# Last expert layer of stream 1: results scattered to token rows block by block, four plain loads in place of sixteen gathers

**Profile.** The page is one execution under the profiler, slowest core; times in us unless marked ns, Lnnn a source line. Parts: engine busy times, 40 slices in busy tenths (PEclk is TensorE's granted clock), DMA queues, the critical chain, the costliest instruction groups (busy, mean ns, idle before and its releaser), DMA issues.

```text
span 1407.6 us, 15013 instructions
## 1 busy us (share of the span) xinstructions
PE 1099.6 (78%) x4959; PEld 698.7 (50%) x4959; DVE 886.3 (63%) x1889; ACT 615.1 (44%) x1182; POOL 280.8 (20%) x258
## 2 busy tenths in 40 slices
PE   4978657757977799787596966799999898886691
PEld 2536322334744534453384623564555547875591
DVE  6787779987468757758645898625627524452342
ACT  3433385425542267543258951372344336332240
POOL 3000113324120102130410262202000140031304
PEclk9999767778989999888899987999999799897796
DMA  8100000004510000000144410450000026366492
GB/s 319 48 0 1 0 0 1 0 1 127 167 45 1 0 1 0 0 1 1 60 147 159 127 35 8 150 175 15 1 0 0 1 81 242 135 229 202 165 335 59
DMA packets 49412, 107.04 MB, mean 76 GB/s; under 512 B 4840, under 2 KB 32368, under 8 KB 48688
## 3 DMA queue, kind: packets, MB, share of 16 engines
q1 hardware_dynamic: 44656, 92.74, 19.8%
q0 software_dynamic: 4096, 8.40, 1.9%
q10 hardware_dynamic: 576, 4.87, 0.8%
HBM read 91.24 MB, written 14.75 MB: 75 GB/s over the span
## 4 chain that ended last, share of the span: by engine, by line
PE 46%; DVE 22%; ACT 13%; issue 8%; POOL 4%; DMA 3%; another core or an unknown queue 2%; SPq 0%; DVEq 0%; POOLq 0%; ACTq 0%
PE ps L1969 6%; PE ps L1907 5%; PE ps L1688 5%; PE ps L1636 4%; PE ps L1802 4%; DVE up L1388 4%; PE ps L1877 3%; POOL slots_dram L750 2%; PE ps L1742 2%; ACT big L988 2%; DVE big L1395 2%; PE ps L1958 2%; PE ps L2007 2%; DVE cv L1192 1%
## 5 line engine op out<-in xcount | busy, mean ns | idle before, releaser
L1388 DVE TENSOR_TENSOR_SCAN up<-cv,big 128x512 f32<-128x512 f32 x128 | 152.7, 1232 | 21.6 <-ACT cv L941 17.4
L1802 PE MATMUL ps<-big,consts 128*128 128x512 f32 x256 | 152.1, 726 | 2.4 <-DVE big L1395 2.4
L730 POOL TENSOR_TENSOR big<-big,mt 128x512 f32<-128x512 f32 x64 | 85.4, 1339 | 293.7 <-ACT mt L934 159.0
L1907 PE MATMUL ps<-big,expert_ring 128*128 128x128 f32 x904 | 124.7, 286 | 23.8 <-ACT key L985 11.6
L690 POOL TENSOR_TENSOR rstd<-ve,nhalf 128x4 f32<-128x4 f32 (+1 forms) x33 | 38.6, 1171 | 522.4 <-DVE ve L1151 421.4
L1907 PEld LDWEIGHTS ps<-big,expert_ring 128*128 128x128 f32 x904 | 115.5, 200 | 34.3 <-issue 22.4
L1819 PE MATMUL ps<-q,row_pick 96*128 96x512 bf16 x128 | 54.1, 448 | 78.5 <-DVE big L1395 62.9
L1969 PE MATMUL ps<-big,weights 128*128 128x512 f32 x256 | 115.4, 597 | 0.0
L1877 PE MATMUL ps<-expert_ring,big 128*128 128x128 f32 x664 | 89.5, 278 | 5.5 <-ACT big L988 3.8
L941 ACT ACTIVATE cv<-big,nega 128x512 f32<-128x512 f32 x128 | 87.1, 715 | 15.2 <-DVE up L1388 14.6
L1877 PEld LDWEIGHTS ps<-expert_ring,big 128*128 128x128 f32 x664 | 82.2, 193 | 14.9 <-ACT big L988 8.9
(11 more groups left out here) (258 smaller groups left out, 2051.3 us busy)
## 6 DMA issues: line engine op xcount, KB each, us to landing
expert_ring<-in_e_dram SPq DMA_DIRECT2D x53, 578.0 KB
expert_ring<-in_e_dram SPq DMA_DIRECT2D x30, 836.0 KB
weights<-in_e_dram SPq DMA_DIRECT2D x16, 836.0 KB, 6.4
big<-slots_dram SPq DMA_DIRECT2D x21, 256.0 KB, 4.3
results_dram<-mt SPq DMA_DIRECT2D x21, 256.0 KB, 3.9
weights<-in_w_dram ACTq DMA_DIRECT2D x1, 3072.0 KB, 15.3
slots_dram<-big SPq DMA_DIRECT2D x2, 1024.0 KB, 10.5
weights<-in_w_dram SPq DMA_DIRECT2D x1, 1600.0 KB, 9.1
```

Of the source, the lines that this page charges most:

```text
L730: pool.tensor_tensor(BIG2[s][:, 1, :], BIG1[s][:, 3, :], MT[s][:, 0:T], ALU.mult).then_inc(m_d1[s], 1)
L1388: dve.tensor_tensor_scan(UP[s][:, j, PAD:PAD + T], CV[s][:, j, :], BIG2[s][:, j, :], 0.0, ALU.mult, ALU.add).then_inc(m_scan[s], 1)
L1802: pe.matmul(bank(s, j), ident, BIG2[s][:, 2 + j, :], start=(n == 0), stop=(n == NM - 1))\
L1907: last = pe.matmul(expert_bank(m, s, r, b)[:, k * P:(k + 1) * P], expert_slot(m, s, b)[:, r * T + k * P:r * T + (k + 1) * P], XGT[s][:, b ...
```

**Old kernel.**

| | before |
|---|---|
| median of 3 executions | 1401.97 us (1400.01 to 1402.21) |
| profiled execution, its own time | 1409.45 us |
| span of the profile | 1407.6 us |
| PE busy | 1099.6 us (78%) |
| DVE busy | 886.3 us (63%) |
| POOL busy | 280.8 us (20%) |
| row scatters to the slots, L750 | 64, mean 993 ns |
| row gathers from the results (into the first of the two buffers), L760 | 40, mean 1005 ns |
| mean granted TensorE clock | 0.882 of full speed |

**Task.**

```python
x = x + _L3_ffn_ref(_layernorm(x, axis=-1), Wg, w_gate, b_gate, w_up, b_up, w_down, b_down)

def _L3_ffn_ref(x, Wg, w_gate, b_gate, w_up, b_up, w_down, b_down):
    K = 2
    B, S, D = x.shape
    E = Wg.shape[1]
    xt = x.reshape(B * S, D)
    logits = xt @ Wg
    probs = jax.nn.softmax(logits, axis=-1)
    topv, topi = jax.lax.top_k(probs, K)
    topv = topv / jnp.sum(topv, axis=-1, keepdims=True)
    combine = jnp.sum(jax.nn.one_hot(topi, E, dtype=xt.dtype) * topv[..., None], axis=1)
    g = jnp.einsum('nd,edf->enf', xt, w_gate) + b_gate[:, None, :]
    u = jnp.einsum('nd,edf->enf', xt, w_up) + b_up[:, None, :]
    h = jax.nn.silu(g) * u
    y = jnp.einsum('enf,efd->end', h, w_down) + b_down[:, None, :]
    out = jnp.einsum('ne,end->nd', combine, y)
    return out.reshape(B, S, D)
```

**Patch.** Only stream 1's last layer is changed. A list of 23 x 128 numbers is kept in DRAM. It is filled at the start with spare row numbers, and after routing GpSimd scatters into it, with 16 indirect DMAs of 128 four-byte elements, the number of the pair (token and expert) that every slot holds. SyncE loads the list back (label `i0`). VectorE works out the places in the list with five small operations. GpSimd then scatters every finished block of 128 result rows to `rows_dram` at the row of its pair, 23 indirect DMAs in place of six group stores by SyncE; empty slots go to the spare rows. At the end SyncE and ScalarE issue two plain loads each (256 KB a load), and VectorE adds them as before. In the order of SyncE stream 1's stores `y0` to `y5` are gone, and `w6` now stands behind `x5` and `i0`. The lists of turns are changed to match: on GpSimd the list scatters stand ahead of stream 0's 16 gathers and all 23 block scatters behind them; on SyncE six labels of stream 1 (w3, x4, w4, w5, x5, i0; before w3, x4, w4, w5, w6, x5) stand ahead of the first output of stream 0, and four behind it (w6 to w9; before w7, y0, w8, w9).

```diff
@@ -64,7 +64,7 @@
          ("g1", 1), ("b1g", 1), ("conv1_w", 8), ("conv1_b", 2), ("b_dt", 2), ("alog", 32), ("dm", 2),
          ("w1_s", 4), ("w2_s", 4), ("h1_s", 4), ("h2_s", 4), ("normw", 2),
-         ("alpha", 1), ("beta", 1), ("a0", 1), ("w3_s", P)]
+         ("alpha", 1), ("beta", 1), ("a0", 1), ("w3_s", P), ("pairs", 2 * PAIR * NC)]
 POFF = {}
@@ -103,6 +103,10 @@
 
 
+SP_LAST = ["w0", "w1", "x0", "x1", "x2", "x3", "w2", "w3", "x4", "w4", "w5", "x5", "i0", "w6", "w7", "w8", "w9", "w10",
+           "w11", "w12", "w13", "w14", "w15", "w16", "w17", "w18", "w19", "w20", "w21", "w22"]
+
+
 SP_ALONE = ["w0", "w1", "x0", "x1", "x2", "x3", "w2", "w3", "w4", "w5", "w6", "w7", "y0", "w8", "w9", "w10", "w11", "y1",
@@ -117,6 +121,11 @@
 
 
+def placed_by_rows(m, i):
+
+    return (m, i % NS) == (1, 1)
+
+
 def blocks_of(m, i):
@@ -140,43 +149,42 @@
 RUNS = {
...
-        1, 1, 2, 1, 6, 1, 22, 75],
+        1, 1, 2, 1, 6, 1, 21, 1, 1, 74],
...
-        9, 1, 4, 1, 1, 1, 1, 1, 17, 1, 2, 14, 3, 1, 3, 1, 4, 1, 4, 1, 2, 1, 1, 9, 1, 10, 3, 1, 1, 18, 19,
-        16, 16],
+        1, 4, 1, 1, 1, 1, 1, 17, 1, 2, 14, 3, 1, 3, 1, 4, 1, 4, 1, 2, 1, 1, 9, 1, 10, 3, 1, 1, 18, 35, 16, 23],
     "sp": [
-        1, 1, 23, 35, 57, 7, 1, 6, 1, 4, 1, 20],
+        1, 1, 23, 35, 57, 7, 1, 6, 1, 4, 1, 15],
@@ -201,6 +209,8 @@
 
 def sp_order(m, i):
+    if placed_by_rows(m, i):
+        return SP_LAST
     return SP_MOE if members(m, i) == PAIR else SP_ALONE
@@ -319,12 +330,18 @@
                 self.topi = early(s, 296, 8 * c2).bitcast(U32).rearrange("p (c n) -> p c n", c=c2)
                 self.topf = early(s, 360, 8 * c2).rearrange("p (c n) -> p c n", c=c2)
+                self.turnu = small(s, 320, 2 * c2).bitcast(U32)
+                self.turnf = small(s, 408, 2 * c2)
+                self.fore = small(s, 336, 2 * c2)
+                self.spotf = small(s, 352, 2 * c2)
+                self.spotu = small(s, 368, 2 * c2).bitcast(U32)
                 self.past = early(s, 424, nb * NE, 1).rearrange("p (b e) -> p b e", b=nb)
 
         routing = [[Routing(m, s) for s in range(NS)] * ROUNDS for m in range(2)]
         whoi = [small(s, 288, 24, 1).bitcast(I32) for s in range(NB)]
         spans = [early(s, 192, 32).rearrange("p (k e) -> p k e", k=4) for s in range(NB)]
         whof = [early(s, 272, 24, 1) for s in range(NB)]
+        row_of = small(1, 384, NBLK).bitcast(U32)
         trib = sb("tri_bf16", [P, P], BF16)
@@ -563,6 +586,17 @@
             return bank(s, r if m else b % 2)
 
+        def blocks_placed(half):
+
+            return sum(1 for b in range(NBLK) if b // 4 % 2 == half)
+
+        def rows_of(h, r):
+            at = NBLK * P + (r * PAIR + h) * T
+            return rows_d[at:at + T].rearrange("(c p) n -> p c n", p=P)
+
+        def back_to(s, h, r):
+            return YG[s][h][:, r, 0:T].rearrange("p (c n) -> p c n", c=NC)
+
         def chunk(s, c):
@@ -633,6 +667,7 @@
                     sp.dma_start(flat[:, lo:hi], BIG2[1][:, :, :].rearrange("p k n -> p (k n)")[:, 0:hi - lo])\
                         .then_inc(zeroed, 16)
+            sp.dma_start(list_d.rearrange("(p b) o -> p (b o)", p=P), l_d).then_inc(list_filled, 16)
             for i in range(NS, NB):
@@ -658,6 +693,10 @@
                             sp.dma_start(expert_slot(m, s, n)[:, 0:EW[m]], src).then_inc(ring_in[slot], 16)
                             continue
+                        if label[0] == "i":
+                            sp.wait_ge(listed, 16 * 2 * PAIR * NC)
+                            sp.dma_start(row_of, list_d.rearrange("(p b) o -> p (b o)", p=P)).then_inc(list_in, 16)
+                            continue
                         blocks = min(4, blocks_of(m, s) - 4 * n)
@@ -673,6 +712,11 @@
                     for r in range(PAIR * m):
                         yield
+                        if r == 0 and placed_by_rows(m, s):
+                            for half in range(2):
+                                sp.wait_ge(placed[half], 16 * blocks_placed(half))
+                            for h in range(PAIR):
+                                sp.dma_start(back_to(s, h, 0), rows_of(h, 0)).then_inc(row_in[h][0], 16)
                         sp.wait_ge(x_done[layers - 1][s], x_done[layers - 1].at(s, r))
@@ -749,6 +793,23 @@
                                 pool.indirect_dma_start(xs_d[s % NS], bass.IndirectOffsetOnAxis(ap=posu[:, j:j + 1], axis=0),
                                                         xh[h][:, c, :], None).then_inc(scattered[s], 16)
+                    if placed_by_rows(m, s):
+                        for j in range(2 * PAIR * NC):
+                            yield
+                            if j == 0:
+                                pool.wait_ge(list_filled, 16)
+                                pool.wait_ge(spot, 1)
+                            pool.indirect_dma_start(list_d, bass.IndirectOffsetOnAxis(ap=routing[m][s].spotu[:, j:j + 1], axis=0),
+                                                    pr("pairs", j).bitcast(U32), None).then_inc(listed, 16)
+                        for b in range(NBLK):
+                            yield
+                            if b == 0:
+                                pool.wait_ge(list_in, 16)
+                            pool.wait_ge(g.y[s], g.y.at(s, b))
+                            pool.indirect_dma_start(rows_d, bass.IndirectOffsetOnAxis(ap=row_of[:, b:b + 1], axis=0),
+                                                    YS[s][:, b // 4 % 2, b % 4 * P:(b % 4 + 1) * P], None)\
+                                .then_inc(placed[b // 4 % 2], 16)
+                        return
                     for h in range(members(m, s)):
@@ -1072,6 +1133,10 @@
             walk("act", dict(enumerate([state_space(False), feed_forward, mamba, experts(0), attention, ternary,
                                         last_scan, experts(1)])))
+            for half in range(2):
+                act.wait_ge(placed[half], 16 * blocks_placed(half))
+            for h in range(PAIR):
+                act.dma_start(back_to(1, h, 1), rows_of(h, 1)).then_inc(row_in[h][1], 16)
 
@@ -1448,6 +1513,13 @@
                 step(dve.tensor_reduce(v.posf, v.place.rearrange("p r c e -> p (r c) e"), AX.X, ALU.add))
                 dve.tensor_copy(v.posu, v.posf).then_inc(g.pos[s], 1)
+                if placed_by_rows(m, s):
+                    dve.wait_ge(g.pos[s], g.pos.at(s, 0))
+                    step(dve.tensor_scalar(v.turnu, v.posu, 7, None, ALU.logical_shift_right))
+                    dve.tensor_copy(v.turnf, v.turnu)
+                    step(dve.tensor_scalar(v.fore, v.posf, float(NBLK), None, ALU.mult))
+                    step(dve.scalar_tensor_tensor(v.spotf, v.turnf, 1.0 - P * NBLK, v.fore, ALU.mult, ALU.add))
+                    dve.tensor_copy(v.spotu, v.spotf).then_inc(spot, 1)
                 yield
@@ -1461,7 +1533,9 @@
                 dve.wait_ge(g.dn[s], g.dn.at(s, b))
                 group, cols = b // 4, slice(b % 4 * P, (b % 4 + 1) * P)
-                if b % 4 == 0 and group >= 2:
+                if b % 4 == 0 and group >= 2 and placed_by_rows(m, s):
+                    dve.wait_ge(placed[group % 2], 16 * 4 * (group // 2))
+                elif b % 4 == 0 and group >= 2:
                     dve.wait_ge(ys_out[s][group % 2], 16 * (stores(m, s, group % 2, False) + group // 2))
@@ -1472,7 +1546,10 @@
                     for r in range(2):
                         yield
-                        dve.wait_ge(gathered[s][h][r], 64 * sum(members(*v) > h for v in visits(m, s)))
+                        if placed_by_rows(m, s):
+                            dve.wait_ge(row_in[h][r], 16)
+                        else:
+                            dve.wait_ge(gathered[s][h][r], 64 * sum(members(*v) > h for v in visits(m, s)))
                         for c in range(NC):
@@ -2072,6 +2149,8 @@
         "a0": np.concatenate([a0, a0])[:, None],
         "w3_s": np.broadcast_to(f["L2_ffn_w3_s"], (P, P)),
+        "pairs": np.ascontiguousarray(NBLK * P + np.arange(2 * PAIR * NC)[None, :] * P + np.arange(P)[:, None], np.int32)
+                 .view(np.float32),
     }
@@ -2102,7 +2181,7 @@
         "e3": np.concatenate([f["L3_ffn_w_gate"], f["L3_ffn_w_up"], fold(f["L3_ffn_w_down"]),
                               percol(f["L3_ffn_b_gate"]), percol(f["L3_ffn_b_up"]), perrow(f["L3_ffn_b_down"])], 2),
-        "r8": f["L1_attn_W_dt"],
+        "r8": f["L1_attn_W_dt"], "l": (np.arange(NBLK)[None, :] * P + np.arange(P)[:, None]).astype(np.uint32),
     }
@@ -2112,8 +2191,10 @@
     xs, ys = ([nc.dram_tensor(f"{n}{s}_dram", (NBLK * P, P), F32, kind="Internal").ap() for s in range(NS)]
               for n in ("slots", "results"))
-    network(nc, d["x"], d["w"], d["p"], d["c"], d["sel"], d["a"], d["e1"], d["e3"], d["r8"], xs, ys,
-            out.rearrange("b (c p) n -> b p c n", c=NC), layers)
+    lists = nc.dram_tensor("lists_dram", (P * NBLK, 1), U32, kind="Internal").ap()
```

(23 more changed lines are left out.)

**Effect.** New time over old: 1.0048, so close to no change.

| | before | after |
|---|---|---|
| median of 42 executions each | 1404.53 us | 1411.39 us |
| ratio, 95% interval | | 1.0048 (1.0032 to 1.0063) |
| span of the profile | 1407.6 us | 1411.3 us |
| POOL busy | 280.8 us (20%) | 304.2 us (22%) |

The account below looks back on a forecast made before the run. The prediction took the serial tail after the last result as the bound: some 12 us in place of 25.2, 13 less, minus 2.5 given back, makes 10.5 less than the median 1401.97: 1391.5 us, between 1386 and 1398.

Parts of the forecast that it names:

- The list scatters take 20 us of a GpSimd that is idle: Before stream 0's gathers: the 16 list scatters take 20 us from 1271.7 and end before those gathers start at 1298.
- the stall at 1306: In the kernel before, PE's instruction fetch already stalls for some 15 us at 1306, while stream 1's blocks are worked.
- Store and 16 gathers replaced by one scatter and four loads, 13 us less: Tail after the last result: one block scatter, four loads and sums take some 12 us in place of 25.2.
- w6, the weights of block 6, behind stream 0's output costs 2 us: SyncE's order: block 6 starts near 1332, not 1328.12; part of the 3.9 us is won back, 2 us charged.
- The way to the other side: Scattered rows and list writes double stalls during stream 1's blocks: 15 us lost against 13 won, 1405 us; slower 0.06.
- Slowed DMA engines: Part of the slower case (0.06): scattered rows and list writes slow the DMA engines; 15 us lost including instruction-fetch stalls.

**Why the prediction was wrong.**

The forecast was 1391.5 us, 10.5 less than before; measured were 1411.39 against 1404.53, 6.9 us more. **The main cause: the 16 scatters that build the list stand directly behind 16 scatters of rows to their slots, and while GpSimd issues this row of indirect DMAs without a gap, TensorE, VectorE and ScalarE nearly come to a stop. The 20.2 us of list scatters lengthened that stop, and stream 0's gathers came 19.5 us later against the first slot scatter (66.0 us in place of 46.5).** Without the list scatters, with a fixed list in their place and all else of the change kept, the kernel took 1388.82 us against 1405.68 (0.9873); with nothing but the list scatters added, the kernel before took 1424.93 us (1.0124).

- *The list scatters take 20 us of a GpSimd that is idle and end before stream 0's gathers start at 1298; the sum has no term for them.* This is the step that failed. GpSimd was idle there, but its work wasn't free for the others; it cost 19.5 us: the chain of the kernel before already had a piece of 17.34 us, "another core or an unknown queue", beside the 16 slot scatters, and it became two pieces of 7.00 and 32.64 us. The prediction names only the stall at 1306, not this one. Stream 0's gathers, at 1298 to 1318, lie beside that stall at 1306 in the same way; the prediction put it down to TensorE's instruction fetch and didn't tie it to GpSimd's row.
- *Store and 16 gathers replaced by one scatter and four loads, 13 us less.* Right: from the last result to the end it was 28.0 us and became 13.4, so 14.6 less. From the last result the scatter took 2.5 us to land (3 in the estimate), the loads on the chain then 3.5 (5 with their issue), and the sums 4.5.
- *w6, the weights of block 6, behind stream 0's output costs 2 us.* Right in kind and size. From stream 0's first gather to the last result it took 83.0 us in place of 81.6, so 1.4 more; without the list scatters it was 83.7, so 2.1 more. The place agrees: from the issue of stream 0's first output (1325.59 us before, 1342.87 after) to the next start of TensorE on the chain (1336.17 and 1354.97), where it waited for weights, it took 10.6 us and then 12.1. No run changed this order alone.
- *The way to the other side: scattered rows and list writes slow the DMA engines and TensorE's instruction fetch, and stalls such as the one at 1306 double, 15 us lost against 13 won, 1405 us.* The kind of loss is what came, at a chance of 0.06, and it was larger. The place was wrong: from stream 0's first gather to the end of the stall behind it (at 1306 before) it took 22.9 us and then 24.4, so that one did not double; the one beside the slot scatters did. That the instruction fetch is behind it isn't shown.
- *Slowed DMA engines* had no part beside the list scatters: in 1275 to 1295 us the DMA engines were busy for 0.02 of the time.

Shown: a longer stop needs more indirect DMAs, since 16 pows on GpSimd in place of the list scatters left it at the length that the slot scatters alone give it (1386.74 us against 1405.68, 0.987). It grows with their number, since with the 16 list scatters issued twice stream 0's gathers came 86.3 us after the first slot scatter, 20.3 us later again (1425.49 us against 1405.68, 1.0152). Elements of four bytes stop the others as rows of 512 bytes do. SyncE's wait for the finished list isn't the cause, since with nothing but the list scatters added to the kernel before, where nothing waits for them before the end, the gathers came 18.0 us later all the same. And a pause lets the others go on: with one pow of 1.04 us ahead of each list scatter, the kernel took 1395.12 us against 1404.57 (0.9934), 16 us less than the 1411.39 of the changed kernel, though that was measured in another series.

A row without a gap isn't enough, though. Beside stream 0's own 16 slot scatters, one every 1.27 us in 1138 to 1158 us, TensorE was busy for all 20 us in both kernels, with 48 matmuls of 512 columns; in the changed kernel ScalarE had one wait of 4.5 us with an unknown releaser at the row's end. So the stop also depends on what the others run. The many short instructions of the expert blocks are the obvious difference; no run tried it.

Not shown is what exactly the other engines wait for, nor whether the issuing on GpSimd or the writes themselves hold them. The packets of the two instruction queues hint at the supply of instructions. In the changed kernel q14 moved one in 1250 to 1251 us and the next in 1293 to 1294, just behind the stop; q8 moved one in 1244 to 1245 and the next in 1299 to 1300. In the kernel before they were 1252 to 1253 and 1275 to 1276 (q14), and 1246 to 1247 and 1277 to 1278 (q8). Beside the row at 1138 us, which left TensorE busy, neither queue moved a packet in the kernel before. The Trainium skill (Runtime: NRT & Kernel Launch, Instruction fetch mechanics) says that each sequencer fetches its next block of instructions over a DMA queue of its own, and that crossing to a new block costs little and is mostly hidden. If it is this fetch that the row of indirect DMAs holds up, then here it is not hidden but lasts about as long as the row. Against it, ScalarE went on at 1292.76, about a microsecond before q14's packet, so the packet may as well be the next one after the wait; and single packets did move inside such a row (q8 in 1302 to 1303 us in the kernel before, beside stream 0's gathers). No run took the fetches away: the point stays open.

**What to carry to other kernels.**

A row of indirect DMAs on GpSimd isn't free because GpSimd is idle: it may cost its whole length on every engine that has work beside it. Whether it does, the profile tells: look for a piece of the chain with an unknown releaser beside such a row before you make the row longer. Where the row can't be avoided, leave a pause between two of them (1.28 us was enough here, 0.30 us was not; nothing between was tried), or tie each to a step of the other work. When a new preparation is put ahead of a shortened tail, read the chain where the preparation will stand, and not only the tail.

**What the runs showed of the hardware.**

- Indirect DMAs issued every 1.26 us stopped TensorE, VectorE and ScalarE for most of the row, where these worked through the last layer's expert blocks. Each still ran a few instructions inside the row. ScalarE went on 2.7 to 2.9 us behind the end of a row of 16, 3.6 and 4.9 us behind rows of 32, and 7.2 us behind a row of 48.
- Not every such row does it: beside 16 slot scatters at 1.27 us, in 1138 to 1158 us, TensorE was busy for 20.0 of 20 us with matmuls of 512 columns at a granted clock of 1.00.
- At one in 2.31 us (pauses of 1.28 us) ScalarE went from block to block in 2.7 to 3.5 us, and beside the block scatters, one in 2.68 us, in 2.7 us.
- One indirect DMA of 128 elements holds GpSimd for 0.96 us inside these rows whether an element is 4 or 512 bytes, and the others stand still beside both kinds.
- In the part of the stop beside the list scatters the DMA engines moved 1 GB/s and had a share of 0.02. A DMA share doesn't show the cost; the chain does, as a long piece with an unknown releaser.
